# One transfer and one buffer for the B and C rows of a scan step, read from alternating rows in memory

## The chip, the cores and the metric

The kernel runs on all 8 cores of one Trainium2 chip, one sequence of the batch on each; the cores exchange nothing. The metric is the time on the device in microseconds (us) of the slowest core.

## The reference, cut to what matters

Each core computes one block of a network for one sequence of 512 tokens with 128 channels: a layer norm with modulation, a selective state-space scan (below), a second layer norm, and a mixture of 16 experts with 2 shared ones. The change touches only how B and C reach the scan.

```python
xs = silu(conv(x_in))                       # 512 x 128
Bm = xs @ B_w.T + B_b                       # 512 x 32: one value per token and state
Cm = xs @ C_w.T + C_b                       # 512 x 32
dt = clip(softplus(xs @ dt_w.T + dt_b), 0.001, 0.2)

def step(state, inp):                       # state: 128 channels x 32 states
    A_bar = exp(dt_t[:, :, None] * A[None])
    B_bar = dt_t[:, :, None] * B_t[:, None, :]
    state = clip(state * A_bar + B_bar * x_t[:, :, None], -10, 10)
    y = einsum('bn,bdn->bd', C_t, state)
```

## The kernel before, in words

**Tiling.** The 128 channels lie on the 128 partitions, time along the free axis. The 512 tokens are two halves of TB = 256, each half four chunks of CHUNK = 64. The 32 states go in NG = 5 groups of 6, 7, 7, 6, 6. A *step* is one group in one half (steps 0 to 9); a *unit* u is one chunk of one step (units 0 to 39, four to a step, k = u mod 4). Units 0 to 19 are the first half; beside units 20 to 39 run the experts of the first half.

**One unit.** ScalarE fills a PSUM bank with exponentials (`exp`, L795) and an SBUF ring IV with inverse ones (`inv`, L809). GpSimd multiplies the chunk of B in place with U (`ub`, L451) and the chunk of C in place with IV (`wc`, L462). VectorE forms the scan's input from B (`d`, L985), sets the start value (`seed`, L975), scans (`scan`, L991) and multiplies the result of the unit before with C (`prod`, L1001, in place into C). TensorE sums those products over the states (`ysum`, L585), one f32 matmul per state and range of columns. The order of all these on every engine is one list written by `schedule()`; each engine walks the list and runs its own items. VectorE's order in unit 2 is `d` 2, `seed` 2, `prod` 0, `scan` 2, `prod` 1. GpSimd's order at the start is `ub` 1, `ub` 2, `ub` 3, `wc` 0, `wc` 1, `wc` 2, `ub` 4, `wc` 3, `ub` 5, `wc` 4. The B of unit 0 doesn't come from memory: TensorE makes it on the chip (L566, L569).

**How B and C reach the 128 partitions.** TensorE forms B and C of a half with two matmuls (`steps`, L559 and L560) into 64 rows of PSUM, rows 0 to 31 B and 32 to 63 C. VectorE adds the bias `bcb` (64 x 1, made by L900 and L901) and writes BC (L924). SyncE stores the 64 rows to a DRAM tensor `bc_rows` (L382) and waits for the store. Then it reads, for each step, the n rows of B and the n rows of C back, each as one transfer broadcast to all partitions (`rows`, L373 to L378): 768 KB each for 6 states, 896 KB for 7. B has a ring of three buffers Bt, C a ring of three buffers Ct. The six transfers of steps 0 to 2 are issued one after the other right behind the first store (B0, C0, B1, C1, B2, C2). Then the list decides: `load_b` of step s+2 stands in unit k = 0 of step s and waits until all `d` of step s-1 are done; `load_c` of step s+2 stands in unit k = 3 and waits for `ysum_done` of step s-1. SyncE's queue also carries the store of the second half (behind the first six loads), the bias columns of the experts (`load_bias`), one transfer of expert weights per unit from unit 4 on (`load_w`, 386 KB, 18 in all) and, in the second half, the gate rows. SyncE goes through them in order, so a waiting one holds the ones behind it.

**The input side.** SyncE loads the constants in three transfers (L364); the second, `ld_c1`, holds the weights of B and C, the third, `ld_c2`, comes with the b2 rows. GpSimd makes small tables (L438, L441, L442). TensorE transposes the normed input (L547), waits for ScalarE's hT (L749) and does the input projection (L550, L551). ScalarE copies it to XC (L753), VectorE does the convolution (L911, L914), ScalarE the SiLU (L758), and `steps(0)` follows.

Of the kernel before, what the change touches and what calls it, by code (L numbers as in the profile page):

```python
# [6 lines left out]
F32 = mybir.dt.float32  # L7
# [8 lines left out]
P = 128  # L16
# [33 lines left out]
BRING = CRING = 3  # L50
# [25 lines left out]
def schedule():  # L76
# [117 lines left out]
def build(nc, x, consts, wmod, wexp, b2, out):  # L194
    items = schedule()
    with ExitStack() as ctx:
# [42 lines left out]
        bcb = sb("bcb", 1)  # L239
# [22 lines left out]
        with ExitStack() as ring:  # L262
            def rows_of(name, count):
                return [ring.enter_context(nc.sbuf_tensor(f"{name}{i}", [P, GM * TB], F32)) for i in range(count)]

            Bt, Ct, IV = rows_of("Bt", BRING), rows_of("Ct", CRING), rows_of("IV", IRING)
# [13 lines left out]
        B0_PS = F[1][:, 0:SIZES[0] * CHUNK]  # L280
        XC_PARTS = [slice(0, TB + 2 * KW), slice(TB + 2 * KW, T)]
# [26 lines left out]
        names = """g_first clipped c0_ready saved seed_ready shift_ready experts_set ld_x ld_ct ld_id ld_c1 ld_c2 ld_m1 ld_m2 dve_own act_own mexp_set d_set xc_set var_ready rstd_ready  # L308
# [8 lines left out]
        b_loaded = [sem(f"b_loaded{i}") for i in range(BRING)]  # L317
        w_loaded = [sem(f"w_loaded{e}") for e in range(NE)]
        c_loaded = [sem(f"c_loaded{i}") for i in range(CRING)]
# [42 lines left out]
        def _(sp):  # L362
# [54 lines left out]
        def _(pool):  # L417
# [14 lines left out]
            def inv_std(n, w):  # L432
# [6 lines left out]
                           cst("ident").rearrange("p (u g l) -> p g u l", g=G, l=DL)).then_inc(s("order_ready"), 1)  # L439
            pool.wait_ge(s("ld_c2"), 32)  # L440
# [94 lines left out]
        def _(pe):  # L535
# [16 lines left out]
            pe.wait_ge(s("ld_c1"), 16)  # L552

            def steps(b):
# [4 lines left out]
                mm(BC_PS[b][0:N, :], cst("wb")[:, 0:N], cols, start=True, stop=True)  # L559
                mm(BC_PS[b][N:2 * N, :], cst("wc")[:, 0:N], cols, start=True, stop=True).then_inc(s("bc_ps"), 1)  # L560
# [312 lines left out]
        def _(dve):  # L873
# [26 lines left out]
            own(V.tensor_copy(bcb[0:N, :], col(B_B, slice(0, N))))  # L900
            own(V.tensor_copy(bcb[N:2 * N, :], col(C_B, slice(N, 2 * N))))  # L901
# [18 lines left out]
            def steps(b):  # L920
# [3 lines left out]
                V.tensor_scalar(blk(BC, b), BC_PS[b][0:2 * N, :], bcb[0:2 * N, :], None, ALU.add  # L924
# [33 lines left out]
            for what, i in items:  # L958
# [20 lines left out]
                elif what == "d":  # L979
# [5 lines left out]
                    V.tensor_tensor(d, e, chunk(Bt[step % BRING], n, k) if i else d, ALU.mult).then_inc(s("d_done"), 1)  # L985
# [10 lines left out]
                elif what == "prod":  # L996
# [3 lines left out]
                    r = chunk(Ct[step % CRING], n, k)  # L1000
# [213 lines left out]
```

## Time and profile before

| what | us |
|---|---|
| runs of the kernel | 243.41 median of 3 (242.98 to 245.37) |
| the profiled execution, its own time | 245.28 |
| span of its slowest core (core 6), first to last instruction | 243.5 |
| spans of the eight cores, 0 to 7 | 238.3, 239.2, 241.8, 241.4, 238.1, 240.6, 243.5, 240.2 |
| busy on core 6: VectorE, TensorE, ScalarE, GpSimd | 194.4, 182.9, 154.4, 139.6 |

All times in the text are counted from the start of the span. Names of engines in rows: PE is TensorE (PEld its weight loads), DVE VectorE, ACT ScalarE, POOL GpSimd, SP SyncE; SPq is SyncE's queue issuing a DMA. An f32 matmul shows as two records. "Granted clock" is the share of full speed that TensorE was given; 0.50 is 1.2 GHz and 1.00 is 2.4 GHz. KB in the rows counts 1024 bytes.

### The profile page before, as it was taken

What the parts mean: (1) busy time and instruction counts of PE and PEld (TensorE: products, weight loads), DVE (VectorE), ACT (ScalarE), POOL (GpSimd) and SP (SyncE); (2) the same over time, 40 slices, a digit from 0 to 9 for tenths busy, and PEclk for the clock granted to TensorE, in tenths of its full rate; (3) what the DMA queues carried; (4) which work ended last, traced back from release to release, by engine and by line L of the source; (5) the groups of instructions that cost most, each with busy time, mean ns of one, the idle gap of its engine ahead of it and who ended that gap; (6) DMA issues with size and microseconds to landing.
All of it is one profiled execution on the core that took longest, in us unless ns stands there. A gap on an engine that the chain in (4) does not pass through costs nothing.

```text
span 243.5 us, 3865 instructions; the slowest of 8 cores (238.1 to 243.5 us)
## 1 busy us (share of the span) xinstructions
PE 182.9 (75%) x1130; PEld 163.5 (67%) x1130; DVE 194.4 (80%) x371; ACT 154.4 (63%) x437; POOL 139.6 (57%) x154
## 2 busy tenths in 40 slices
PE   0785042553361699788999999999788699999993
PEld 0544042553251697677988788888687599999993
DVE  2468599999999998777999999999968357566665
ACT  2377899988786868465779786787609722423340
POOL 4200776889996933631977597969862014545500
PEclk9999659555578555979999999999999859999999
DMA  6308997699999999704243802620000000000000
GB/s 157 88 11 171 209 265 230 73 252 311 278 286 239 284 308 289 242 0 90 73 122 24 280 26 34 161 46 22 0 3 1 0 0 24 0 0 3 3 3 22
DMA packets 11205, 28.18 MB, mean 116 GB/s; under 512 B 3344, under 2 KB 5808, under 8 KB 11184
## 3 DMA queue, kind: packets, MB, share of 16 engines
q1 hardware_dynamic: 10576, 26.92, 41.8%
q10 hardware_dynamic: 608, 1.01, 1.8%
q8 instruction: 9, 0.15, 0.3%
q14 instruction: 12, 0.10, 0.2%
HBM read 27.52 MB, written 0.41 MB: 115 GB/s over the span
## 4 chain that ended last, share of the span: by engine, by line
PE 29%; POOL 20%; DVE 16%; issue 16%; DMA 11%; ACT 5%; SPq 0%; POOLq 0%; DVEq 0%; ACTq 0%
DMA Ct<-bc_rows 7%; POOL Ct L462 6%; POOL Bt L451 6%; DVE e L991 6%; PE y_sum L585 5%; PE e L642 3%; PE f L609 3%; PE y_sum L642 3%; PE f L604 3%; ACT W1H L831 3%; PE f L605 3%; POOL S L530 3%; PE f L615 2%; DMA GR<-gate_rows 2%; DMA X<-in_x 2%
## 5 line engine op out<-in xcount | busy, mean ns | idle before, releaser
L585 PE MATMUL y_sum<-Ct,y_order 128*128 128x128 f32 (+1 forms) x280 | 50.3, 343 | 39.4 <-DVE Ct L1001 39.4
L585 PEld LDWEIGHTS y_sum<-Ct,y_order 128*128 128x128 f32 x280 | 47.5, 252 | 43.2 <-DVE Ct L1001 30.5
L795 ACT ACTIVATE e<-CC,absA 128x128 f32<-128x128 f32 x217 | 65.6, 354 | 9.8 <-DVE Ct L1001 8.0
L991 DVE TENSOR_TENSOR_SCAN e<-DD,e 128x774 f32<-128x774 f32 (+1 forms) x34 | 63.6, 1870 | 0.3
L462 POOL TENSOR_TENSOR Ct<-Ct,IV 128x384 f32<-128x384 f32 (+1 forms) x40 | 42.1, 1054 | 17.8 <-ACT IV L809 16.3
L451 POOL TENSOR_TENSOR Bt<-Bt,U 128x384 f32<-128x384 f32 (+1 forms) x39 | 41.4, 1064 | 15.2 <-DMA Bt<-bc_rows 15.2
L615 PE MATMUL f<-h2T,WE 128*128 128x256 f32 x144 | 37.9, 386 | 0.0
L520 POOL TENSOR_TENSOR W1L<-WE,W1H 128x512 fp32r<-128x512 f32 x16 | 20.5, 1283 | 26.4 <-DVE HID L1091 19.8
L867 ACT ACTIVATE S<-f,WE 128x256 f32<-128x256 f32 x36 | 15.1, 470 | 29.4 <-PE f L609 29.4
L809 ACT ACTIVATE IV<-CC,negA 128x256 f32<-128x256 f32 x64 | 28.9, 496 | 0.5 <-ACT gT L849 0.5
L642 PE MATMUL y_sum<-WE,HID 128*128 128x128 f32 x208 | 27.9, 277 | 0.7 <-DVE HID L1086 0.5
L642 PEld LDWEIGHTS y_sum<-WE,HID 128*128 128x128 f32 x208 | 25.4, 192 | 1.6 <-DVE HID L1086 0.9
L615 PEld LDWEIGHTS f<-h2T,WE 128*128 128x128 f32 x144 | 25.1, 194 | 2.1
L1001 DVE TENSOR_TENSOR Ct<-e,Ct 128x384 f32<-128x384 f32 (+1 forms) x34 | 19.8, 582 | 5.2 <-POOL Ct L462 2.4
L530 POOL TENSOR_TENSOR S<-S,GR 128x512 f32<-128x512 f32 x16 | 20.3, 1272 | 6.0 <-DMA GR<-gate_rows 4.1
L864 ACT ACTIVATE S<-f 128x512 f32<-128x512 f32 x18 | 10.7, 597 | 17.2 <-PE f L615 16.1
L612 PE MATMUL f<-bsel,brows 100*128 100x256 f32 x72 | 17.8, 330 | 4.1 <-DVE HID L1086 2.8
L985 DVE TENSOR_TENSOR DD<-e,Bt 128x384 f32<-128x384 f32 (+1 forms) x33 | 19.0, 576 | 1.7 <-ACT f L795 1.7
L612 PEld LDWEIGHTS f<-bsel,brows 100*128 100x128 f32 x72 | 11.4, 194 | 9.3 <-DVE HID L1086 7.3
L604 PE MATMUL f<-h2H,W1H 128*128 128x256 f32 x54 | 15.9, 314 | 1.7 <-ACT h2H L825 1.7
L605 PE MATMUL f<-h2H,W1L 128*128 128x256 f32 x54 | 15.0, 297 | 0.0
L831 ACT CAST W1H<-WE 128x512 fp32r<-128x512 f32 x18 | 9.8, 611 | 6.8 <-PE y_sum L585 6.8
(209 smaller groups left out, 304.3 us busy)
## 6 DMA issues: line engine op xcount, KB each, us to landing
WE<-in_wexp SPq DMA_DIRECT2D x18, 386.0 KB, 15.1
Bt<-bc_rows SPq DMA_DIRECT2D x6, 768.0 KB, 8.1
Ct<-bc_rows SPq DMA_DIRECT2D x6, 768.0 KB, 11.9
Bt<-bc_rows SPq DMA_DIRECT2D x4, 896.0 KB, 14.1
Ct<-bc_rows SPq DMA_DIRECT2D x4, 896.0 KB, 14.8
GR<-gate_rows SPq DMA_DIRECT2D x12, 128.0 KB, 3.5
GR<-gate_rows ACTq DMA_DIRECT2D x1, 512.0 KB, 4.7
cs<-in_consts SPq DMA_DIRECT2D x1, 336.0 KB, 3.9
```

Source lines behind the costliest of these rows:

```text
L451: gp.tensor_tensor(r, r, u.unsqueeze(1).broadcast_to([P, n, CHUNK]), ALU.mult).then_inc(s("ub_done"), 1)
L462: gp.tensor_tensor(r, r, chunk(IV[step % IRING], n, k), ALU.mult).then_inc(s("wc_done"), 1)
L530: gp.tensor_tensor(t, t, gate_tile(n).unsqueeze(1).broadcast_to([P, MH, TB]), ALU.mult).then_inc(s("sg_ready"), 1)
L585: last = mm(YSA[:, cols], y_order[:, :], Ct[step % CRING][:, j * TB + cols.start:j * TB + cols.stop], start=first and j == 0, stop=False, ...
L604: mm(to[m], W1H[e][:, part[m]], h2H[:, :], start=m == 0, stop=False, skip_group_check=True)
L605: mm(to[m], W1L[e][:, part[m]], h2H[:, :], start=False, stop=False, skip_group_check=True)
L612: mm(to[m], brows[1 if c0 else 0][0:KB, :], bsel[0:KB, e * MH + m:e * MH + m + 1].broadcast_to([KB, TB]), start=m == 0, stop=False, skip_g ...
L615: last = mm(to[m], W[e][:, part[m]], h2T[b][:, :], start=False, stop=m == MH - 1, skip_group_check=True)
L642: last = mm(to[:, j * D:(j + 1) * D], HID[x % 2][:, m * TB + j * P:m * TB + (j + 1) * P], W[e][:, 2 * H + m * D:2 * H + (m + 1) * D], star ...
L795: last = A(eb(i)[:, j * SEG + 1:(j + 1) * SEG].rearrange("p (t w) -> p t w", w=2), c, ACT.Exp, scale=absA[:, n0 + j:n0 + j + 1])
L809: A(IV[step % IRING][:, j * TB:(j + 1) * TB], blk(CC, b), ACT.Exp, scale=negA[:, FIRST[g] + j:FIRST[g] + j + 1]).then_inc(s("inv_done"), 1)
L991: own(V.tensor_tensor_scan(e, DD[i % 2][:, 0:n * SEG], e, 0.0, ALU.subtract, ALU.min))
```

## The change

B and C get one ring of three buffers, BCt, twice as wide. In a buffer the rows alternate: B of state 0, C of state 0, B of state 1, and so on. To make the rows alternate in memory too, the 64 columns of the weights of B and C are interleaved into one table `wbc`, so that one matmul gives B and C alternating; the bias is brought into the same order by a small matmul with an interleaved identity, `alternate`, and a new `bcb2`. The step's rows are then one contiguous stretch, read by one transfer of 1,536 KB or 1,792 KB. The first loads are three transfers, the rest seven; each waits for `ysum_done` of the step that used the buffer, and it stands in unit k = 2 of the list. The number of bytes, the stores, the scan's operations and their order on VectorE, GpSimd, ScalarE and TensorE are the same otherwise.

```diff
-        if k == 0:
-            out += [("load_b", step + BRING - 1)] * (BRING <= step + BRING - 1 < STEPS)
-        if k == KC - 1:
-            out += [("load_c", step + CRING - 1)] * (CRING <= step + CRING - 1 < STEPS)
+        if k == 2:
+            out += [("load_rows", step + RING - 1)] * (RING <= step + RING - 1 < STEPS)
...
-            Bt, Ct, IV = rows_of("Bt", BRING), rows_of("Ct", CRING), rows_of("IV", IRING)
+            BCt, IV = rows_of("BCt", RING, 2), rows_of("IV", IRING, 1)
...
+        BCB_PS = EB[1][0:2 * N, 1023:1024]
...
+        def b_chunk(step, n, k, kind=0):
+            return BCt[step % RING][:, 0:2 * n * TB].rearrange("p (n w t) -> p n w t", w=2, t=TB)[:, :, kind, k * CHUNK:(k + 1) * CHUNK]
+        def c_chunk(step, n, k):
+            return b_chunk(step, n, k, 1)
...
-            for i in range(BRING):
-                rows(i, 0, Bt[i]).then_inc(b_loaded[i], 16)
-                rows(i, N, Ct[i]).then_inc(c_loaded[i], 16)
+            for i in range(RING):
+                load_rows(i)
...
-                if what == "load_b":
-                    sp.wait_ge(s("d_done"), KC * (i - BRING + 1))
-                    rows(i, 0, Bt[i % BRING]).then_inc(b_loaded[i % BRING], 16)
-                elif what == "load_c":
-                    sp.wait_ge(s("ysum_done"), i - CRING + 1)
-                    rows(i, N, Ct[i % CRING]).then_inc(c_loaded[i % CRING], 16)
+                if what == "load_rows":
+                    sp.wait_ge(s("ysum_done"), i - RING + 1)
+                    load_rows(i)
...
(GpSimd, between the y_order copy and the experts table)
+            pool.wait_ge(s("ld_c1"), 16)
+            for kind, w in enumerate(("wb", "wc")):
+                gp.tensor_copy(alternate[:, kind::2], cst("ident")[:, kind * N:(kind + 1) * N]).then_inc(s("alternate_ready"), 1)
+                gp.tensor_copy(wbc[:, kind::2], cst(w)[:, 0:N]).then_inc(s("wbc_ready"), 1)
...
(GpSimd, ub and wc: both now wait for the one transfer)
-                    pool.wait_ge(b_loaded[step % BRING], 16 * (step // BRING + 1))
-                    r = chunk(Bt[step % BRING], n, k)
+                    pool.wait_ge(bc_loaded[step % RING], 16 * (step // RING + 1))
+                    r = b_chunk(step, n, k)
...
(TensorE, between the transposes and the input projection)
+            pe.wait_ge(s("alternate_ready"), 2)
+            pe.wait_ge(s("bcb_set"), 2)
+            mm(BCB_PS, alternate[0:2 * N, :], bcb[0:2 * N, :], start=True, stop=True).then_inc(s("bcb_ps"), 1)
...
-                mm(BC_PS[b][0:N, :], cst("wb")[:, 0:N], cols, start=True, stop=True)
-                mm(BC_PS[b][N:2 * N, :], cst("wc")[:, 0:N], cols, start=True, stop=True).then_inc(s("bc_ps"), 1)
+                mm(BC_PS[b][0:2 * N, :], wbc[:, :], cols, start=True, stop=True).then_inc(s("bc_ps"), 1)
...
(VectorE, ahead of the convolution)
+            dve.wait_ge(s("bcb_ps"), 1)
+            own(V.tensor_copy(bcb2[0:2 * N, :], BCB_PS))
+            own.wait()
```

## Rows read from the trace of the kernel before

**Rows 1.** Busy time of each engine by stretch, core 6 (columns as named)

```profile
core 6: us, PE busy (x) PEld busy (x) DVE busy (x) ACT busy (x) POOL busy (x), PEclk, DMA share, GB/s
...
20.00:30.00 10.00, 1.60 (x12) 1.35 (x10) 6.69 (x12) 9.29 (x30) 3.85 (x5) 0.78 0.97 202
30.00:40.00 10.00, 4.50 (x24) 4.05 (x24) 9.48 (x14) 9.22 (x30) 6.62 (x8) 0.70 1.02 273
40.00:50.00 10.00, 3.35 (x14) 3.06 (x14) 9.68 (x13) 9.97 (x32) 8.38 (x8) 0.64 0.60 124
```

**Rows 2.** Waits of POOL, core 6 (total us, times, longest us)

```profile
POOL Bt L451 <- DMA Bt<-bc_rows: 15.2, 2, 14.7
...
POOL Ct L462 <- DMA Ct<-bc_rows: 1.5, 1, 1.5
```

**Rows 3.** One piece of the chain that ended last, core 6 (start, us, what)

```profile
19.06 16.81 DMA Ct<-bc_rows
```

**Rows 4.** Timeline of core 6, 17 to 39 us (start, us, engine, line, operation)

```profile
17.72 0.35 SPq L378 DMA_DIRECT2D Bt<-bc_rows  x1
...
24.67 2.90 POOL L451 TENSOR_TENSOR Bt<-Bt,U 128x384 f32<-128x384 f32 x3 [14.70 <-DMA Bt<-bc_rows]
25.61 3.68 ACT L809 ACTIVATE IV<-CC,negA 128x256 f32<-128x256 f32 x9
25.76 0.56 DVE L985 TENSOR_TENSOR DD<-e,Bt 128x384 f32<-128x384 f32 x1 [1.71 <-ACT f L795]
...
29.05 2.90 POOL L462 TENSOR_TENSOR Ct<-Ct,IV 128x384 f32<-128x384 f32 x3 [1.48 <-DMA Ct<-bc_rows]
30.07 0.56 DVE L1001 TENSOR_TENSOR Ct<-e,Ct 128x384 f32<-128x384 f32 x1 [1.34 <-POOL Ct L462]
30.57 1.77 DVE L991 TENSOR_TENSOR_SCAN f<-DD,f 128x774 f32<-128x774 f32 x1
...
36.01 0.63 DVE L985 TENSOR_TENSOR DD<-e,Bt 128x448 f32<-128x448 f32 x1
...
38.51 1.13 POOL L462 TENSOR_TENSOR Ct<-Ct,IV 128x448 f32<-128x448 f32 x1 [2.86 <-ACT IV L809]
```

**Rows 5.** Tile Ct, core 6: transfers C0 and C1, issue and landing

```profile
L378 SPq DMA_DIRECT2D Ct<-bc_rows x1: 432/432/432, 18.1 to 18.1; - x1
...
DMA to landing us min/median/max: 10.8/10.8/10.8
...
L378 SPq DMA_DIRECT2D Ct<-bc_rows x1: 1661/1661/1661, 19.1 to 19.1; - x1
...
DMA to landing us min/median/max: 16.8/16.8/16.8
```

**Rows 6.** Core 6, input side: timeline rows, then the transfer ld_c1

```profile
9.64 2.07 PE L550 MATMUL f<-hT,cs 128*128 128x264 f32 x4 [0.66 <-ACT hT L749]
9.71 0.26 POOL L442 TENSOR_TENSOR bsel<-cs 128x36 fp32r<-128x36 f32 x1
...
20.54 0.50 PE L576 MATMUL f<-sct,wmod_sb 128*128 128x1 f32 x4
...
L364 SPq DMA_DIRECT2D cs<-in_consts x1: 328/328/328, 4.7 to 4.7; - x1
...
DMA to landing us min/median/max: 3.9/3.9/3.9
```

**Rows 7.** Core 6: transfer C5 (tile Ct), and the first use of B5 (timeline)

```profile
L378 SPq DMA_DIRECT2D Ct<-bc_rows x1: 327/327/327, 69.8 to 69.8; - x1
...
DMA to landing us min/median/max: 14.1/14.1/14.1
...
82.89 0.99 POOL L451 TENSOR_TENSOR Bt<-Bt,U 128x384 f32<-128x384 f32 x1
```

**Rows 8.** Busy time by stretch, core 6: weights and rows together; second half

```profile
54.00:73.00 19.00, 8.30 (x40) 7.62 (x40) 17.38 (x27) 14.92 (x49) 18.43 (x26) 0.58 0.98 295
...
120.00:140.00 20.00, 19.40 (x130) 16.89 (x130) 19.58 (x27) 16.19 (x50) 14.43 (x13) 1.00 0.56 150
```

**Rows 9.** Timeline of POOL, core 4, the fastest: its first wc

```profile
27.30 2.90 POOL L462 TENSOR_TENSOR Ct<-Ct,IV 128x384 f32<-128x384 f32 x3 [3.13 <-ACT IV L809]
```

More of the change, by code:

```diff
@@ L49 @@
 SEG = 2 * CHUNK + 1
-BRING = CRING = 3
+RING = 3
 IRING = 2
@@ L238, in build @@
         kap = sb("kap", NB * KC)
-        bcb = sb("bcb", 1)
+        bcb, bcb2 = sb("bcb", 1), sb("bcb2", 1)
+        wbc, alternate = sb("wbc", 2 * N), sb("alternate", 2 * N)
         BC = sb("BC", T, F32, 2 * N)
@@ L262, in build, with rows_of @@
         with ExitStack() as ring:
-            def rows_of(name, count):
-                return [ring.enter_context(nc.sbuf_tensor(f"{name}{i}", [P, GM * TB], F32)) for i in range(count)]
-            Bt, Ct, IV = rows_of("Bt", BRING), rows_of("Ct", CRING), rows_of("IV", IRING)
+            def rows_of(name, count, kinds):
+                return [ring.enter_context(nc.sbuf_tensor(f"{name}{i}", [P, GM * kinds * TB], F32)) for i in range(count)]
+            BCt, IV = rows_of("BCt", RING, 2), rows_of("IV", IRING, 1)
         for e in range(DEDICATED, NE):
@@ L306, in build @@
         GD = nc.dram_tensor("gate_rows", (E, TB), F32).ap()
[L308 removed]
+        names = """wbc_ready alternate_ready bcb_set bcb_ps g_first clipped c0_ready saved seed_ready shift_ready experts_set ld_x ld_ct ld_id ld_c1 ld_c2 ld_m1 ld_m2 dve_own act_own mexp_set d_set xc_set var_ready rstd_ready
             xn_ready xg_done sct_ready mod_ps modr_ps modc_ready hT_ps hT_ready inp_ps xc_ready z_ready
@@ L316, in build @@
         sems = {n: sem(n) for n in names}
-        b_loaded = [sem(f"b_loaded{i}") for i in range(BRING)]
+        bc_loaded = [sem(f"bc_loaded{i}") for i in range(RING)]
         w_loaded = [sem(f"w_loaded{e}") for e in range(NE)]
-        c_loaded = [sem(f"c_loaded{i}") for i in range(CRING)]
         g_loaded = [sem(f"g_loaded{i}") for i in range(GRING)]
@@ L371, in _, with load_rows @@
             sp.dma_start(b2_sb[:, :], b2).then_inc(s("ld_c2"), 16)
-            def rows(step, row0, tile):
+            def load_rows(step):
                 b, g = divmod(step, NG)
                 n0, n = FIRST[g], SIZES[g]
-                r0 = b * 2 * N + row0 + n0
-                src = BCD[r0:r0 + n, :].rearrange("n t -> (n t)")
-                return sp.dma_start(tile[:, 0:n * TB], src.unsqueeze(0).broadcast_to([P, n * TB]))
+                r0 = 2 * (b * N + n0)
+                src = BCD[r0:r0 + 2 * n, :].rearrange("n t -> (n t)")
+                sp.dma_start(BCt[step % RING][:, 0:2 * n * TB], src.unsqueeze(0).broadcast_to([P, 2 * n * TB])
+                             ).then_inc(bc_loaded[step % RING], 16)
             def store_rows(b):
@@ L459, in _ @@
                     pool.wait_ge(s("inv_done"), inverses_before(step + 1))
-                    pool.wait_ge(c_loaded[step % CRING], 16 * (step // CRING + 1))
-                    r = chunk(Ct[step % CRING], n, k)
-                    gp.tensor_tensor(r, r, chunk(IV[step % IRING], n, k), ALU.mult).then_inc(s("wc_done"), 1)
+                    pool.wait_ge(bc_loaded[step % RING], 16 * (step // RING + 1))
+                    r = c_chunk(step, n, k)
+                    gp.tensor_tensor(r, r, inverse(IV[step % IRING], n, k), ALU.mult).then_inc(s("wc_done"), 1)
                 elif what == "seeds":
@@ L552, in _ @@
             pe.wait_ge(s("ld_c1"), 16)
+            pe.wait_ge(s("wbc_ready"), 2)
             def steps(b):
@@ L585, in y_sum @@
                     last = mm(YSA[:, cols], y_order[:, :],
-                              Ct[step % CRING][:, j * TB + cols.start:j * TB + cols.stop],
+                              BCt[step % RING][:, (2 * j + 1) * TB + cols.start:(2 * j + 1) * TB + cols.stop],
                               start=first and j == 0, stop=False, skip_group_check=True)
@@ L898, in _ @@
             V.engine_nop().then_inc(s("modc_ready"), 1)
-            own(V.tensor_copy(bcb[0:N, :], col(B_B, slice(0, N))))
-            own(V.tensor_copy(bcb[N:2 * N, :], col(C_B, slice(N, 2 * N))))
+            V.tensor_copy(bcb[0:N, :], col(B_B, slice(0, N))).then_inc(s("bcb_set"), 1)
+            V.tensor_copy(bcb[N:2 * N, :], col(C_B, slice(N, 2 * N))).then_inc(s("bcb_set"), 1)
             dve.wait_ge(s("ld_c1"), 16)
             V.tensor_scalar(absA[:, :], cst("alog_d"), -5.0, 2.0, ALU.max, ALU.min).then_inc(s("abs_in"), 1)
+            dve.wait_ge(s("bcb_ps"), 1)
+            own(V.tensor_copy(bcb2[0:2 * N, :], BCB_PS))
+            own.wait()
             def conv(b):
@@ L923, in steps @@
                     dve.wait_ge(s("dt_ps"), b + 1)
-                V.tensor_scalar(blk(BC, b), BC_PS[b][0:2 * N, :], bcb[0:2 * N, :], None, ALU.add
+                V.tensor_scalar(blk(BC, b), BC_PS[b][0:2 * N, :], bcb2[0:2 * N, :], None, ALU.add
                                 ).then_inc(s("bc_ready"), 1)
@@ L984, in _ @@
                         dve.wait_ge(s("ub_done"), i)
-                    V.tensor_tensor(d, e, chunk(Bt[step % BRING], n, k) if i else d, ALU.mult).then_inc(s("d_done"), 1)
+                    V.tensor_tensor(d, e, b_chunk(step, n, k) if i else d, ALU.mult).then_inc(s("d_done"), 1)
                 elif what == "scan":
@@ L999, in _ @@
                     own.wait()
-                    r = chunk(Ct[step % CRING], n, k)
+                    r = c_chunk(step, n, k)
                     V.tensor_tensor(r, segs(eb(i), n)[:, :, 2:SEG:2], r, ALU.mult).then_inc(s("prod_done"), 1)
```

2 lines of the change are left out of this document (1 added, 1 removed).

## The prediction

> **What bounds the kernel now.** I read the busy times by stretch first. From 20 to 30 us VectorE is busy only 6.69 us of 10 while the DMA engines are full (share 0.97, 202 GB/s); from 30 us on VectorE is at 9.48 and then 9.68 of 10 [rows 1]. So the scan is bound by VectorE once it runs, and there is one gap ahead of it. What stands in that gap? The waits of GpSimd say it: 14.7 us in one piece for a Bt transfer, and 1.5 us for a Ct transfer [rows 2]. The timeline puts them in order. `ub` 1 starts at 24.67, when B0 has landed; `ub` 1 to 3 take 2.90 us; then GpSimd idles 1.48 us until C0 has landed, and `wc` 0 starts at 29.05. VectorE idles 1.34 us for it, does `prod` 0 at 30.07 and `scan` 2 at 30.57 [rows 4]. From `scan` 2 on, VectorE has next to nothing to wait for, so the start of `scan` 2 sets the rest of the scan: whatever moves that start moves the end.
>
> One trap: the chain that ended last runs for 16.81 us through a Ct transfer issued at 19.06 [rows 3]. That is C1, landed at 19.06 + 16.8 = 35.9 [rows 5], and the first use of it is `wc` 4 at 38.51, which waited for ScalarE's IV [rows 4]. C1 has 2.6 us to spare; the transfer that decides is C0.
>
> **The first step's rows (the main term).** Before, B0 and C0 were two transfers. B0, issued at 17.72, let GpSimd start at 24.67, and its three `ub` ran while C0 was still on its way. C0 landed at 18.1 + 10.8 = 28.9 [rows 4, 5]. After, `ub` 1 and `wc` 0 wait for the same transfer of 1,536 KB. It carries what B0 and C0 carried together, with nothing ahead of it in the queue, on DMA engines that were full in this stretch [rows 1]. So I take it to land where C0 landed, at 28.9. What was hidden beside C0 then comes behind it. Step by step on core 6:
> - `ub` 1 starts 0.14 us after the landing (29.05 - 28.91, as `wc` 0 did), at 29.05.
> - `wc` 0 stood behind three `ub` and took a third of 2.90: 2.90 + 0.97 = 3.87 us to its end, and `prod` 0 can follow at 32.9 at the earliest.
> - VectorE is the longer way. Before, from the start of `ub` 1 (24.67) it was 1.09 us to `d` 1 (25.76). Then follow `seed` 1 and `scan` 1 (1.77 us), `d` 2, `seed` 2. With `d` 1 at 29.05 + 1.09 = 30.14, `scan` 1 starts some 0.67 us later at 30.8, `d` 2 and `seed` 2 end at about 33.0 and `prod` 0 starts at about 33.2 instead of 30.07. `scan` 2 starts 0.50 us behind it (30.57 - 30.07), at 33.7.
> - The shift is 33.7 - 30.57 = 3.15 us.
>
> Bounds of this term. If the merged transfer landed at 24.5, as B0 did, `wc` 0 would still need IV: six of the nine inverses, 25.61 + 6 x 0.41 = 28.1 [rows 4], so `prod` 0 at 29.1 and `scan` 2 at 29.6, that is -1.0 us. If it landed as late as C1 did (35.9), it would be +10; nothing speaks for that, since C1 had two further transfers ahead. I take 28.9 because the bytes are the same, with 1 us to either side.
>
> Does a later engine give it back? No: ScalarE's `exp` 3 waits for `prod` 0 and shifts too; from 40 to 50 us ScalarE is busy 9.97, VectorE 9.68 [rows 1]. There is no idle time downstream of the gap that the shift could be taken from. In the first half GpSimd's later waits are for IV (38.51, 2.86 us [rows 4]), and IV shifts with the rest. On core 4, the fastest, `wc` 0 waited for IV and not for C0 [rows 9]; there the loss is smaller, but the slowest core sets the time.
>
> **The second and third transfer.** The new BC1 should land where C1 did, at 35.9 [rows 5]. `ub` 4 then starts at 36.1 and ends at 37.2. GpSimd's queue before it is busy until 29.05 + 2.90 + 2.90 = 34.9. It is needed by `d` 4, before at 36.01 [rows 4], now at 39.2. That is 2 us of cover: cost 0, and if BC1 came 3 us late, 1 us.
>
> **The input side.** Four copies on GpSimd wait for `ld_c1`, which lands at 4.7 + 3.9 = 8.6. The nearest row for one is L442, 128x36 in 0.26 us [rows 6]. The third one frees TensorE: 8.6 + 3 x 0.26 = 9.4. TensorE's projection waited for hT until 9.64 anyway. The added matmul has one column; L576 shows two such in 0.50 us, 0.25 us each [rows 6], so it ends at 9.65 to 9.7, with a margin for its wait perhaps 9.9. I take +0.2 us, between 0 and +0.9 (copies of 0.4 us each and a matmul that isn't overlapped at all). This delay goes through the convolution, the store and the transfers one to one. The new copy of `bcb2` and its wait on VectorE stand in its idle time ahead of the convolution: nothing. One matmul of 64 columns in place of two of 32: VectorE takes the result only behind its own convolution: nothing, at most 0.1 either way. The last `ub`, `wc`, `d`, `prod` and matmuls read the same runs of 64 or 128 values with another step between states: nothing, bounded by 0.02 us on each of 40 units, +0.8 at worst.
>
> **The later transfers.** B5 was issued when the `d` were done; now both wait for the sums, and BC5 stands in the queue ahead of the weights of unit 11. C5 is the nearest row: issued at 69.8, landed 14.1 us later at 83.9, behind a full queue [rows 7] (share 0.98, 295 GB/s [rows 8]). BC5 waits for the same sum (69.8 + 3.3 = 73.1), and has one weight transfer less ahead of it (386 KB, about 1.3 us at that rate). With the queue still full it lands at 82.6; if the queue ran dry in between, up to 3.3 us later, 85.9. The first `ub` of step 5 ran at 82.89 and shifts to 86.2 [rows 7]. So the cover shrinks from about 6 us to between 0.3 and 3.6: cost 0, at worst some +1. Steps 3, 4 and 6 have the same pattern with a little more room; in the second half the DMA engines are at a share of 0.56 [rows 8] and I count nothing. Ten issues fewer on SyncE are worth nothing, since it waits most of the time. The second store still lies behind the same bytes, so the weights start when they did.
>
> **The sum.** 3.15 + 0.2 = 3.35 us, all on the path. The profiled execution was 245.28 (span 243.5): 248.6 for it. It lies 1.87 us above the median of the runs shown, so I put the same shift on the median: 243.41 + 3.3 = 246.7 us.
>
> **Rivals.**
> - *The larger transfer is quicker.* Suppose it goes at the rate of the mixed stretch, 295 GB/s [rows 8], instead of 1,573,000 bytes in 11.2 us, 140 GB/s. That is 5.3 us plus about 2 us ahead of the first byte: landed at 25.0. Then `wc` 0 waits for IV and `scan` 2 starts at 29.6 to 29.7, -0.9 us; with the input side -0.7: 242.7 us. It decides once the landing is before 25.9. For it: 202 GB/s in 20 to 30 us is low beside 273 and 295 with equally full DMA engines, and larger pieces could help. Against: six transfers stood queued back to back, so a fixed cost per transfer was already overlapped, and the stretch was full. Not slower: 12%. The Trainium skill, "DMA: Bandwidth & Descriptors", section "Bandwidth", says to batch transfers to 1 MiB or more for over three quarters of the peak; 768 KB lies below and 1,536 KB above, and by that rule this rival would hold. The trace doesn't bear it out where transfers queue: the DMA share was 0.97 with the small ones.
> - *Part is given back.* The loss at the gap is under 3 us because the landing comes a little earlier, or a stall later closes: 1.2 to 2.3 us in all, 244.6 to 245.7. 20%.
> - *A late row transfer.* BC1 or BC5 comes after its use, so that the shift of 3.3 has 1 to 2.5 us added: 247.9 to 249.2. For it: the cover of BC5. Against: bytes and order are nearly the same. 13%.
> - *The forecast,* 245.8 to 247.8 us: 55%.
>
> **How the numbers follow.** A measurement of this kernel can tell about 1%, 2.4 us, from no change. Slower by more than that, above 245.85: forecast and late transfer, less their edges, 0.63. Within 1%: first and second rival and the edge, 0.34. Faster by over 1%: 0.03. Range for 8 in 10: 243.3 to 248.7; the forecast's own is 245.8 to 247.8.
>
> **What the profile after would show.** `ub` 1 starts near 29 us on core 6, 28 to 30 on the cores where `wc` 0 had waited for C0, and `wc` 0 follows 2.9 us later with no wait for a transfer. `scan` 2 starts some 3.3 us later. VectorE's idle time in 20 to 30 us grows by that, and from 35 to 180 us its waits are as before. The projection L550 starts 0 to 0.4 us later. No wait of GpSimd for a BCt transfer beyond the first, or under 1 us. I am wrong if the first `ub` starts before 27 us on the slow cores, if `ub` 12, 16 or 20 wait, or if the shift at `scan` 2 isn't found again at the end.

## The result, and the profile after

| | us |
|---|---|
| before, median of 4 runs beside it | 243.63 (242.98 to 245.37) |
| after, median of 4 runs | 246.01 (245.62 to 246.36) |
| ratio, 95% interval | 1.0106 [1.0076, 1.0136] |
| the profiled execution of after | 245.88 (span 244.0, core 5) |

The change costs 1.1%, 2.4 us; 246.7 had been forecast. Ratios, and the spans called those of the compared runs, leave out executions in a slower state of the chip that comes up whatever the kernel, so a ratio is not quite the quotient of the medians beside it. The first view of after, the span and clock of each core:

```profile
core 0: 243.0 us, clock 0.867
core 1: 242.9 us, clock 0.858
core 2: 241.7 us, clock 0.863
core 3: 241.7 us, clock 0.870
core 4: 241.8 us, clock 0.871
core 5: 244.0 us, clock 0.836
core 6: 243.1 us, clock 0.865
core 7: 240.2 us, clock 0.877
```

Core 6, the slowest before, shows a span 0.4 us shorter than before. That is no gain of the change. Its last scan starts 2.7 us later than before (181.20 against 178.49); the work behind that scan took 65.0 us in the one execution and 61.9 in the other, and on the other cores of both kernels it takes anything between these two. Which core ends last is drawn anew in each execution, and the profiled execution of before lay at the top of its runs. So I compare positions in the stream of work, and means over the eight cores. The mean of the cores' spans over the compared runs is 241.64 us after. For the kernel before it is 239.15, over 24 executions taken beside the experiments below, as the spans of those beside the first comparison were not kept. That is +2.5 us in the mean of all cores, and not on one core alone.

Where it comes from, by stretch, on core 6 (same columns as [rows 1]):

```profile
20.00:30.00 10.00, 0.00 (x0) 0.00 (x0) 4.25 (x9) 9.59 (x30) 0.43 (x1) 0.70 0.95 218
30.00:40.00 10.00, 2.85 (x12) 2.64 (x12) 8.55 (x13) 5.18 (x17) 8.45 (x9) 0.50 0.88 313
40.00:50.00 10.00, 4.98 (x22) 4.63 (x22) 9.68 (x14) 10.00 (x33) 7.45 (x7) 0.67 0.62 140
```

VectorE does 4.25 us of work in 20 to 30 us where it did 6.69 [rows 1], and 8.55 where it did 9.48. From 40 us on it is as full as before, 9.68. GpSimd does nothing until the first transfer lands. Its waits for transfers of rows are one line in place of the two of [rows 2]:

```profile
POOL BCt L458 <- DMA BCt<-bc_rows: 19.6, 1, 19.6
```

The timeline of core 6 (columns as in [rows 4]) shows the order that the prediction described:

```profile
26.02 3.68 ACT L820 ACTIVATE IV<-CC,negA 128x256 f32<-128x256 f32 x9
29.57 2.89 POOL L458 TENSOR_TENSOR BCt<-BCt,U 128x384 f32<-128x384 f32 x3 [19.56 <-DMA BCt<-bc_rows]
30.66 0.56 DVE L999 TENSOR_TENSOR DD<-e,BCt 128x384 f32<-128x384 f32 x1 [6.25 <-POOL BCt L458]
31.14 0.16 DVE L989 TENSOR_TENSOR e<-e,R 128x6 f32<-128x6 f32 x1
31.33 1.77 DVE L1005 TENSOR_TENSOR_SCAN e<-DD,e 128x774 f32<-128x774 f32 x1
32.42 2.90 POOL L469 TENSOR_TENSOR BCt<-BCt,IV 128x384 f32<-128x384 f32 x3
33.02 0.54 DVE L999 TENSOR_TENSOR DD<-f,BCt 128x384 f32<-128x384 f32 x1
33.47 0.16 DVE L989 TENSOR_TENSOR f<-e,R 128x6 f32<-128x6 f32 x1
34.15 0.56 DVE L1015 TENSOR_TENSOR BCt<-e,BCt 128x384 f32<-128x384 f32 x1 [0.52 <-DVE f L989]
34.62 1.76 DVE L1005 TENSOR_TENSOR_SCAN f<-DD,f 128x774 f32<-128x774 f32 x1
...
35.28 1.12 POOL L458 TENSOR_TENSOR BCt<-BCt,U 128x448 f32<-128x448 f32 x1
```

`ub` 1 (L458) starts at 29.57 instead of 24.67, `wc` 0 (L469) follows its three `ub` at 32.42 with no wait of its own, and `scan` 2 (the second L1005) starts at 34.62 instead of 30.57 [rows 4]. Two things in these rows need care. The landing is 0.6 us later than C0's was on this core, and `prod` 0 (L1015) has 0.52 us of idle time ahead of it that is put down to VectorE's own `seed`. The tile row of the transfer, issued at 18.2, against C0's 10.8 [rows 5]:

```profile
L384 SPq DMA_DIRECT2D BCt<-bc_rows x1: 349/349/349, 18.2 to 18.2; - x1
...
DMA to landing us min/median/max: 11.3/11.3/11.3
```

One core is one draw. In the profiled executions of merged first rows (after, after_again, e3, e8, e9), they land between 24.7 and 29.4 us, and another core is early each time. There is an order in it, though. Take the cores as pairs, 0 and 1, 2 and 3, 4 and 5, 6 and 7. In 19 of the 20 pairs one core's first `ub` comes 1.9 to 3.9 us ahead of the other's, and the mean of the two hardly moves (26.5 to 28.0). In 18 of the 20 the early one is the core that had issued the transfer earlier, counted from the start of its own span, by as little as 0.07 us. So about half of the cores are late in each execution. Why it is so, these traces don't show. The start of `scan` 2 on cores 0 to 7:

| | 0 | 1 | 2 | 3 | 4 | 5 | 6 | 7 | mean |
|---|---|---|---|---|---|---|---|---|---|
| before | 29.12 | 30.00 | 29.60 | 30.72 | 28.82 | 31.18 | 30.57 | 29.28 | 29.91 |
| after | 30.81 | 33.46 | 30.99 | 33.12 | 33.33 | 32.78 | 34.62 | 31.00 | 32.51 |

The mean moves by 2.60 us, and the start of the last scan by 2.46 (177.31 to 179.77), as the mean span. Nearly all of it passes straight through: on cores 0 and 7 each scan from there to the end is 1.6 to 1.7 us later than before. Two places between 90 and 120 us make exceptions.

The first looks like time given back. The 20th and 21st scan, with `scan` 2 as the first (90 to 100 us), start 5.6 us apart on all cores before, and 4.93 on cores 3, 4 and 6 of after. Before, on core 6, VectorE waited there for a sum of TensorE:

```profile
92.71 0.42 DVE L1017 SCALAR_TENSOR_TENSOR yg<-y_sum,ZG 128x256 f32<-128x256 f32 x1 [0.59 <-PE y_sum L585]
```

After, on core 6, it found the sum ready:

```profile
96.06 0.41 DVE L1031 SCALAR_TENSOR_TENSOR yg<-y_sum,ZG 128x256 f32<-128x256 f32 x1
```

That is 0.7 us on three of eight cores, 0.26 in the mean. Is it the change's doing? The same 4.93 stands on 10 of 40 cores in the profiled executions of the five kernels that have no late `scan` 2 (before, e2, e4, e6, e7), and on 22 of 56 in the seven executions that have it. The difference is too small to count on.

The second is why core 5 ends last and not core 6. In 104 to 112 us core 5 was granted 0.63 and core 6 1.00 (busy times by stretch, columns as in [rows 1]):

```profile
104.00:112.00 8.00, 6.24 (x23) 5.46 (x23) 5.31 (x18) 5.56 (x19) 3.88 (x4) 0.63 0.03 11
```

and right behind it VectorE of core 5 waits for an expert's result, made by TensorE and passed on by ScalarE, where core 6 waited 0.81 us:

```profile
115.60 0.69 DVE L1086 SCALAR_TENSOR_TENSOR S<-S,f 128x512 f32<-128x512 f32 x1 [2.84 <-ACT S L875]
```

2.0 us more than core 6: enough to undo the 1.8 us by which its `scan` 2 was ahead. This too falls on kernels with and without the loss: 3 of 40 cores and 4 of 56. The seven are the cores that were granted 0.61 to 0.71 in 104 to 112 us; they take 149.1 to 149.3 us from `scan` 2 to the last scan. The 81 cores with a granted clock of 1.00 there take 146.5 to 147.4, and the eight between (0.79 to 0.88) 146.9 to 148.1. So the change moves the start, and these times behind it come up in any kernel.

### The profile page after: what moved, and what is told of

Same layout as the page of the kernel before. It is cut to its first block, busy times and chain, and to the rows that moved or that the text cites. A ratio compares the mean times of both kernels' runs of the same rounds, so it can differ in the third digit from the quotient of the medians.

```text
span 244.0 us, 3858 instructions; the slowest of 8 cores (240.2 to 244.0 us)
## 1 busy us (share of the span) xinstructions
PE 182.8 (75%) x1128; PEld 162.6 (67%) x1128; DVE 194.2 (80%) x372; ACT 154.5 (63%) x437; POOL 140.1 (57%) x158
## 4 chain that ended last, share of the span: by engine, by line
PE 35%; POOL 19%; DVE 17%; issue 16%; DMA 6%; ACT 5%; POOLq 0%; DVEq 0%; ACTq 0%
DVE e L1005 7%; POOL BCt L469 7%; PE f L626 6%; POOL BCt L458 6%; PE y_sum L596 6%; PE y_sum L653 4%; DMA BCt<-bc_rows 4%; PE e L653 3%; ACT W1H L842 3%; PE f L620 3%; PE f L615 3%; PE f L616 3%; PE f L623 2%; POOL S L537 2%; DMA X<-in_x 1%
## 5 line engine op out<-in xcount | busy, mean ns | idle before, releaser
L596 PE MATMUL y_sum<-BCt,y_order 128*128 128x128 f32 (+1 forms) x280 | 52.0, 351 | 40.9 <-DVE BCt L1015 40.9
L596 PEld LDWEIGHTS y_sum<-BCt,y_order 128*128 128x128 f32 x280 | 49.0, 258 | 44.9 <-DVE BCt L1015 29.1
L806 ACT ACTIVATE e<-CC,absA 128x128 f32<-128x128 f32 x217 | 65.6, 354 | 12.3 <-DVE BCt L1015 10.4
L1005 DVE TENSOR_TENSOR_SCAN e<-DD,e 128x774 f32<-128x774 f32 (+1 forms) x34 | 63.6, 1869 | 0.3
L469 POOL TENSOR_TENSOR BCt<-BCt,IV 128x384 f32<-128x384 f32 (+1 forms) x40 | 42.0, 1053 | 19.0 <-ACT IV L820 19.0
L458 POOL TENSOR_TENSOR BCt<-BCt,U 128x384 f32<-128x384 f32 (+1 forms) x39 | 41.3, 1062 | 17.6 <-DMA BCt<-bc_rows 17.6
L626 PE MATMUL f<-h2T,WE 128*128 128x256 f32 x144 | 38.8, 393 | 0.0
L653 PE MATMUL y_sum<-WE,HID 128*128 128x128 f32 x208 | 27.8, 277 | 0.7 <-DVE HID L1100 0.5
L626 PEld LDWEIGHTS f<-h2T,WE 128*128 128x128 f32 x144 | 25.6, 198 | 2.2
L1015 DVE TENSOR_TENSOR BCt<-e,BCt 128x384 f32<-128x384 f32 (+1 forms) x34 | 19.8, 581 | 4.3 <-POOL BCt L469 1.1
L999 DVE TENSOR_TENSOR DD<-e,BCt 128x384 f32<-128x384 f32 (+1 forms) x33 | 19.0, 576 | 5.1 <-POOL BCt L458 5.1
L875 ACT ACTIVATE S<-f 128x512 f32<-128x512 f32 x18 | 10.8, 598 | 17.5 <-PE f L626 16.0
L615 PE MATMUL f<-h2H,W1H 128*128 128x256 f32 x54 | 14.9, 298 | 1.7 <-ACT h2H L836 1.7
L1086 DVE SCALAR_TENSOR_TENSOR S<-S,f 128x512 f32<-128x512 f32 x18 | 12.2, 676 | 2.8 <-ACT S L875 2.8
```

Of the source, the lines that this page charges most:

```text
L458: gp.tensor_tensor(r, r, u.unsqueeze(1).broadcast_to([P, n, CHUNK]), ALU.mult).then_inc(s("ub_done"), 1)
L469: gp.tensor_tensor(r, r, inverse(IV[step % IRING], n, k), ALU.mult).then_inc(s("wc_done"), 1)
L596: last = mm(YSA[:, cols], y_order[:, :], BCt[step % RING][:, (2 * j + 1) * TB + cols.start:(2 * j + 1) * TB + cols.stop], start=first and ...
L615: mm(to[m], W1H[e][:, part[m]], h2H[:, :], start=m == 0, stop=False, skip_group_check=True)
L626: last = mm(to[m], W[e][:, part[m]], h2T[b][:, :], start=False, stop=m == MH - 1, skip_group_check=True)
L653: last = mm(to[:, j * D:(j + 1) * D], HID[x % 2][:, m * TB + j * P:m * TB + (j + 1) * P], W[e][:, 2 * H + m * D:2 * H + (m + 1) * D], star ...
```

## The experiments

The theory: the loss is the hidden `ub` work that now stands behind the landing of C0. The rivals: the input side; the later freeing of B's buffers; the larger transfer itself. All results in one table, "first `ub`" and "`scan` 2" as means over the eight cores of the profiled execution, "span" as the mean of the cores' spans over the compared runs (before: 239.15 beside after_again, e1, e2 and e4, and used for after too; 239.30 beside e3, e5, e6 and e7). e8 and e9 have one execution each and stand at the end of this part:

| kernel | ratio, 95% interval | first `ub` | `scan` 2 | span |
|---|---|---|---|---|
| before | | 23.64 | 29.91 | 239.15, 239.30 |
| after | 1.0106 [1.0076, 1.0136] | 27.45 | 32.51 | 241.64 |
| after_again | 1.0138 [1.009, 1.0187] | 27.12 | 32.19 | 242.53 |
| e1_wait_c0 | 1.0107 [1.0072, 1.0143] | 27.78 | 32.48 | 241.84 |
| e2_late_free | 1.0008 [0.9963, 1.0053] | 23.42 | 29.65 | 239.43 |
| e3_laid_out | 1.0133 [1.0085, 1.0182] | 26.76 | 31.45 | 241.40 |
| e4_split_first | 0.9984 [0.994, 1.0027] | 23.43 | 29.69 | 239.57 |
| e5_b1_ahead | 1.0188 [1.0133, 1.0243] | 23.36 | 32.84 | 242.53 |
| e6_c0_halves | 1.0044 [1.001, 1.0077] | 22.98 | 29.58 | 239.71 |
| e7_b0_less | 1.0023 [0.9979, 1.0066] | 24.03 | 29.78 | 239.33 |

**after_again**, the changed kernel once more in the set of the experiments.

> The changed kernel, timed again beside the parts. Main theory (what stood hidden beside C0 comes behind the merged transfer): 1.010 to 1.014 times the kernel before, as scan 2 of the profiled cores started 1.4 to 4.5 us later, 2.6 us in the mean. Rival (noise and the TensorE clock of one core): the ratio falls to within 1.005.

248.0 against 244.04. The interval overlaps that of the first comparison.

**e1_wait_c0: the wait alone, in the kernel before.**

```diff
                     pool.wait_ge(b_loaded[step % BRING], 16 * (step // BRING + 1))
+                    if step == 0:
+                        pool.wait_ge(c_loaded[0], 16)
```

> The kernel before, with one wait more: the ub of step 0 wait for C0 as well as for B0. No transfer, buffer or table is changed. Main theory: this alone gives the whole loss. C0 landed 18.1 + 10.8 = 28.9 us in the kernel before on core 6, so ub 1 starts near 29, scan 2 near 33.7 (+3.15 there, +1.0 to +3.15 over the cores), and the time is 2.3 to 3.2 us longer, ratio 1.010 to 1.013. Rival (the loss comes from the input side or from the buffers that are freed as a whole): scan 2 later, but ratio under 1.004, since a shift at the start is taken back downstream.

246.28 us, 1.0107. One wait, with the six small transfers and everything else of before, costs as much as the whole change. GpSimd on core 6:

```profile
28.48 2.90 POOL L453 TENSOR_TENSOR Bt<-Bt,U 128x384 f32<-128x384 f32 x3 [18.33 <-DMA Ct<-bc_rows]
31.34 2.90 POOL L464 TENSOR_TENSOR Ct<-Ct,IV 128x384 f32<-128x384 f32 x3
```

**e4_split_first: the change without that wait.** The tables are laid out ahead (as in e3). The first group of each half keeps its B rows in front of its C rows, and step 0 comes as two transfers with a semaphore each; the other nine steps keep one transfer and one buffer.

```diff
+                if step == 0:
+                    for half, done in ((0, bc_loaded[0]), (1, s("c0_loaded"))):
+                        src = BCD[half * n:(half + 1) * n, :].rearrange("n t -> (n t)")
+                        sp.dma_start(BCt[0][:, half * n * TB:(half + 1) * n * TB],
+                                     src.unsqueeze(0).broadcast_to([P, n * TB])).then_inc(done, 16)
+                    return
...
+                    if step == 0:
+                        pool.wait_ge(s("c0_loaded"), 16)
                     r = c_chunk(step, n, k)
```

> The changed kernel, with two edits. The weights of C's table and the bias come already interleaved from the host's layout (no copies on GpSimd, no bias matmul), and in the first group of each half the rows lie as six of B, then six of C, so that step 0 can be read by two transfers with a semaphore each; all other steps keep one transfer and one buffer. Main theory: ub 1 starts again near 21 to 25 us, scan 2 near where it was before, ratio to the kernel before 0.997 to 1.003. Rival (merged transfers and the shared ring cost by themselves in the steady stretch): ratio stays at 1.005 or more.

244.33, 0.9984: the loss is gone. On core 6 B0 landed early, and `wc` 0 waited for IV:

```profile
21.87 2.90 POOL L462 TENSOR_TENSOR BCt<-BCt,U 128x384 f32<-128x384 f32 x3 [12.59 <-DMA BCt<-bc_rows]
27.64 2.91 POOL L475 TENSOR_TENSOR BCt<-BCt,IV 128x384 f32<-128x384 f32 x3 [2.87 <-ACT IV L822]
```

With e1 this closes the main question from both sides. Put in alone, the wait costs 1.07%. Taken out of the merged kernel with its tables laid out (e3, 1.0133, below), by splitting step 0 alone, it leaves no loss, though nine larger transfers and the shared ring are still there.

**e2_late_free: only the later loading.** In the kernel before, both transfers of a step stand at k = 2 and wait for the sums.

```diff
-        if k == 0:
+        if k == 2:
             out += [("load_b", step + BRING - 1)] * (BRING <= step + BRING - 1 < STEPS)
-        if k == KC - 1:
             out += [("load_c", step + CRING - 1)] * (CRING <= step + CRING - 1 < STEPS)
...
-                    sp.wait_ge(s("d_done"), KC * (i - BRING + 1))
+                    sp.wait_ge(s("ysum_done"), i - BRING + 1)
```

> The kernel before, with the loads of B and C of steps 3 to 9 both in unit k = 2 of the list and both waiting for the sums of the step three back, still as two transfers into two buffers. This is the part 'freed as a whole' alone. Main theory: ratio 0.997 to 1.003, no wait of GpSimd for Bt or Ct beyond the two before. Rival (late freeing costs): waits of GpSimd for Bt of steps 3 to 6, 0.5 us or more in all, and ratio 1.003 or above.

Nothing: 1.0008. GpSimd has as many waits for B on core 6 as in [rows 2], with the same first one, and none for the later loads:

```profile
POOL Bt L450 <- DMA Bt<-bc_rows: 15.9, 2, 14.7
```

**e3_laid_out: the change without its input side.** The host lays the weights and biases of B and C out alternating; the four copies of GpSimd, the small matmul and two of VectorE's three small copies are gone.

```diff
-            for kind, w in enumerate(("wb", "wc")):
-                gp.tensor_copy(alternate[:, kind::2], cst("ident")[:, kind * N:(kind + 1) * N]).then_inc(s("alternate_ready"), 1)
-                gp.tensor_copy(wbc[:, kind::2], cst(w)[:, 0:N]).then_inc(s("wbc_ready"), 1)
...
-            mm(BCB_PS, alternate[0:2 * N, :], bcb[0:2 * N, :], start=True, stop=True).then_inc(s("bcb_ps"), 1)
...
-            V.tensor_copy(bcb[0:N, :], col(B_B, slice(0, N))).then_inc(s("bcb_set"), 1)
-            V.tensor_copy(bcb[N:2 * N, :], col(C_B, slice(N, 2 * N))).then_inc(s("bcb_set"), 1)
...
-            dve.wait_ge(s("bcb_ps"), 1)
-            own(V.tensor_copy(bcb2[0:2 * N, :], BCB_PS))
+            own(V.tensor_copy(bcb2[0:2 * N, :], col(C_B, slice(0, 2 * N))))
```

> The changed kernel without its input side: the interleaved weights and the bias come already in this order from the host's layout, so the four copies on GpSimd, the wait and the small matmul on TensorE and the copy of the bias from PSUM are gone. The merged transfers stay. Main theory: the input side is worth 0 to 0.3 us, so the ratio to the kernel before stays at 1.009 to 1.013, and the first ub starts at 25 to 29.6 us as in the changed kernel. Rival (the input side is a good part of the loss): ratio 1.006 or under.

1.0133: the loss stays, so the input side isn't the bulk of it. An interval of 0.5% to either side can't tell 0.2 us; the positions can. The first matmul of the projection starts at 9.32 us before and 9.30 after, the first row transfer is issued at 17.41 and 17.50 (means over the eight cores). The profile of after says why (core 6):

```profile
9.17 0.21 POOL L446 COPY wbc<-cs 128x32 f32<-128x32 f32 x1
...
9.30 0.35 PE L557 MATMUL e<-bcb,alternate 64*64 64x1 f32 x2
9.34 1.02 ACT L760 ACTIVATE hT<-f,mc 128x264 f32<-128x264 f32 x2 [4.75 <-PE f L554]
...
9.96 0.81 PE L560 MATMUL f<-hT,cs 128*128 128x264 f32 x1 [0.31 <-ACT hT L760]
```

The copies take 0.21 us at a step of 0.15 us, where I had reckoned 0.26 each one behind the other, and the small matmul is over before hT is there. The projection (L560) waited for hT alone.

**e5_b1_ahead: C0 behind one more transfer.** Is it the landing of C0 that counts, as against the chain's C1? In the kernel before, the first transfers go in the order B0, B1, C0, C1, B2, C2.

> The kernel before, with the first transfers in the order B0, B1, C0, C1, B2, C2: C0 has 896 KB more ahead of it, B0 is where it was. This delays wc 0 alone and leaves ub 1 to 3 early. Main theory (the start of scan 2 sets the end, one to one): C0 lands near 32 us instead of 25 to 29.6, scan 2 starts 3 to 3.5 us later on the cores where wc 0 had waited for C0 and 1 to 3 on the others, and the time rises by as much, ratio 1.010 to 1.015. Rival (a shift at the start is partly taken back downstream): ratio less than half of what scan 2's shift gives.

1.0188, at the upper end and beyond it, with an interval that reaches down to 1.0133. `scan` 2 moves by 2.93 us on average, the span by 3.2; so little or nothing is taken back downstream. On core 6:

```profile
33.42 2.89 POOL L465 TENSOR_TENSOR Ct<-Ct,IV 128x384 f32<-128x384 f32 x3 [4.74 <-DMA Ct<-bc_rows]
```

B0 alone ahead is worth nothing if C0 comes late: the gap ends with whichever comes last.

**e6_c0_halves: could C0 be made quicker?** In the kernel before, C0 goes as two halves in time, so that `wc` 0 and `wc` 1 wait for the first half only; its pieces are 512 B instead of 6 KB.

```diff
+                if i == 0:
+                    n = SIZES[0]
+                    for half, done in ((0, c_loaded[0]), (1, s("c0_late"))):
+                        part = slice(half * TB // 2, (half + 1) * TB // 2)
+                        sp.dma_start(Ct[0][:, 0:n * TB].rearrange("p (n t) -> p n t", t=TB)[:, :, part],
+                                     BCD[N:N + n, part].unsqueeze(0).broadcast_to([P, n, TB // 2])).then_inc(done, 16)
```

> The kernel before, with C0 in two transfers, tokens 0 to 127 and then 128 to 255, each with its semaphore; wc 0 and wc 1 wait for the first alone. Its pieces are 512 bytes long instead of 6 KB. Main theory: the first half lands 2 us ahead of where C0 did, wc 0 is then bound by ScalarE's inverses (27.3 to 28.1 us), scan 2 starts at 28.8 to 29.7 on all cores, and the kernel is 0.3 to 1.0 us faster than before, ratio 0.996 to 0.999. Rival (short pieces go more slowly): the first half lands no earlier than C0 did, or B1 is late for ub 4, ratio 1.000 or above.

The gain that I had expected isn't there: 1.0044, slower if anything. `wc` 0 waited for IV on seven of the eight cores, as it had on three before, so C0 was no longer last; but `scan` 2 came only 0.3 us earlier on average. And on four cores B1 was now late, by 2.6 to 2.95 us, on core 0 most. Core 0:

```profile
29.20 2.94 POOL L471 TENSOR_TENSOR Ct<-Ct,IV 128x384 f32<-128x384 f32 x3 [0.70 <-ACT IV L818]
35.09 1.13 POOL L458 TENSOR_TENSOR Bt<-Bt,U 128x448 f32<-128x448 f32 x1 [2.95 <-DMA Bt<-bc_rows]
```

The span rose by 0.4 us. How much of that is B1 I did not separate.

**e7_b0_less: fewer bytes in B0.** `ub` 0 doesn't need the first 64 tokens of B0; left out, the pieces are 768 B instead of 6 KB. The first chunk of B0 is not read by anything.

```diff
+                    sp.dma_start(Bt[0][:, 0:n * TB].rearrange("p (n t) -> p n t", t=TB)[:, :, CHUNK:TB],
+                                 BCD[0:n, CHUNK:TB].unsqueeze(0).broadcast_to([P, n, TB - CHUNK])).then_inc(b_loaded[0], 16)
```

> The kernel before, with B0 loaded without its first 64 tokens, which nothing reads (the B of unit 0 is made on the chip): 576 KB instead of 768 KB, in pieces of 768 bytes instead of 6 KB. Main theory: B0 and C0 land 0.7 to 1 us earlier, scan 2 starts up to 0.8 us earlier on the cores that waited for C0, ratio 0.997 to 1.000. Rival (short pieces go more slowly): B0 lands no earlier than before (21.3 to 25.3 us), ratio 1.000 or above.

1.0023, no difference. A quarter of the bytes less made B0 land no earlier (first `ub` at 24.03 against 23.64 on average).

**e8_dve_stream and e9_pool_tables: the 0.37 us ahead of `prod` 0.** From `scan` 1 to `scan` 2 it is 3.28 to 3.30 us on all eight cores of the changed kernel, in both profiled executions, and 2.92 to 2.93 us in e1 and e3, where the same operations follow the same late landing. e8 is e3 with VectorE's two small copies and a wait put back; e9 is the changed kernel without them and without the small matmul, with GpSimd's four copies kept.

```diff
(e8, against e3)
+            V.tensor_copy(bcb[0:N, :], col(B_B, slice(0, N))).then_inc(s("bcb_set"), 1)
+            V.tensor_copy(bcb[N:2 * N, :], col(C_B, slice(N, 2 * N))).then_inc(s("bcb_set"), 1)
+            dve.wait_ge(s("bcb_set"), 2)
             own(V.tensor_copy(bcb2[0:2 * N, :], col(C_B, slice(0, 2 * N))))
```

> The laid-out kernel with two small copies and one wait put back into VectorE's list ahead of the convolution (the copies go into a tile that nobody reads). In the changed kernel the starts of scan 1 and scan 2 lie 3.30 us apart on every core, with 0.52 us of idle time ahead of prod 0; in the laid-out kernel 2.92 us. Theory 1, the place of the instructions in VectorE's own stream: the 3.30 us come back here, on all cores, though neither the tables made on the chip nor the small matmul are there. Theory 2, something of GpSimd's tables or of the matmul's bank: it stays 2.92. No time can tell 0.37 us; the interval is what is read.

> The changed kernel with GpSimd's four copies and the interleaved table as they are, but the bias in the new order from the host, so that VectorE makes one small copy instead of three and has no wait ahead of it, and the small matmul is gone. Theory 1 (VectorE's stream): scan 1 to scan 2 falls to 2.92 us on all cores. Theory 2a (GpSimd's copies or table): it stays 3.30. Theory 2b (the matmul's bank): 2.92 as well, but then the kernel with the copies put back has 2.92 too.

e8 has 3.28 to 3.30 us on all eight cores, e9 2.92 to 2.93. Core 6 of e8:

```profile
31.97 0.16 DVE L980 TENSOR_TENSOR f<-e,R 128x6 f32<-128x6 f32 x1
32.66 0.56 DVE L1006 TENSOR_TENSOR BCt<-e,BCt 128x384 f32<-128x384 f32 x1 [0.53 <-DVE f L980]
```

and core 6 of e9:

```profile
32.22 0.16 DVE L983 TENSOR_TENSOR f<-e,R 128x6 f32<-128x6 f32 x1
32.48 0.56 DVE L1009 TENSOR_TENSOR BCt<-e,BCt 128x384 f32<-128x384 f32 x1
```

So 0.37 us of the gap in the changed kernel hang on what VectorE's list holds some 25 us earlier. The tables, the matmul and the layout have no part in it. It isn't the two small copies by themselves either: e1 makes them too (L902, L903) and has 2.92. What the kernels with the longer gap have in common is three small copies of the bias and a wait there; e1 has two copies, e3 and e9 one. Whether the number of instructions counts, their place or the wait, these runs don't show. The one time of each (248.37 and 247.59 beside 243.2) can't tell 0.37 us.

## Why the prediction came out as it did

*What bounds.* Right: e1 and e4 show that the start of `scan` 2 sets the end (mean shift 2.57 and -0.22 us, span +2.7 and +0.4; ratios 1.0107 and 0.9984). The trap in [rows 3] was one: the chain named a transfer that had 2.6 us to spare, for e1 has the whole loss with C1 issued where it was. No run delays C1 alone.

*The main term.* The way of reckoning held, the size was off: 3.15 us forecast, 2.60 measured as a mean over the cores. Three parts make that up.
- The forecast was worked out on core 6, where C0 decided. On cores 0, 4 and 7 `wc` 0 had waited for IV, so there was less to lose. The row of core 4 [rows 9] had shown it, and I set it aside because "the slowest core sets the time". But the slowest core is drawn by landing and clock anew in each execution, so the mean counts. The steps behind the landing were sized right: from the first `ub` to `scan` 2 the prediction has 33.7 - 29.05 = 4.65 us, and e1 has 4.70 in the mean. The same reckoning with the mean landing of C0 before, 27.8, gives 27.8 + 0.14 + 4.65 = 32.6, less 29.91: 2.7 us.
- The landing was 0.5 us earlier in the mean, 27.3 against 27.8 (and 27.0 in after_again); on core 6 0.6 us later. "It lands where C0 landed" was nearly right for the mean and not for a core: on core 2 `ub` 1 started at 25.92, where C0 had let `wc` 0 start at 28.07. By the prediction's own sign ("wrong if the first `ub` starts before 27 us on the slow cores") this step fails there, and in after_again on cores 2 and 6 (25.01 and 25.47). Core 5 (27.72) misses the forecast of 28 to 30.
- The 0.37 us ahead of `prod` 0 were not foreseen: 2.7 - 0.5 + 0.37 = 2.6 us. That the result lies so near the reckoning with means is in part luck, as these two nearly cancel.

*The input side.* The step that failed: +0.2 us forecast, 0 to 0.1 measured (the first row transfer is issued at 17.50 against 17.41). The four copies overlap, at 0.15 us apart, and the projection waits for hT alone, so it starts where it did (9.32 and 9.30 in the mean).

*The later transfers.* As forecast, 0. The profile of after has no wait for a BCt transfer behind the first on core 6; the largest found on any core was 0.65 us, for BC1, where VectorE had work. All waits behind the first, in this and the other merged kernels, are for BC1. e2 confirms the later freeing by itself.

*The rivals.* "The larger transfer is quicker" does not hold in the size that it needed: the mean landing is 27.3, and it decides below 25.9. Three cores had it just below that (first `ub` at 25.74 to 25.94), but so had core 2 of e1 with small transfers (25.80, behind C0). Something of it is there, though: from the issue of the first to the landing of the last of the same bytes it is 10.1 to 10.4 us with 768 KB per transfer (means over the cores in before, e1 and e2) and 9.35 to 9.8 with 1,536 KB (after, after_again, e3, e8, e9). That is some 0.8 us less, 7%, and the wait that comes with it costs more. Whether the larger transfer does it or its longer pieces (12 KB for 6 KB) no run separates. The rule of the Trainium skill, "DMA: Bandwidth & Descriptors", section "Bandwidth", is to batch to 1 MiB or more; this case bears it out weakly, by these 0.8 us, and not as a gain of the kernel. "Part is given back" came true in its first half: the mean landing was a little earlier. Behind the gap I had written that there is no idle time to take from, on views that ended at 50 us and began again at 54 and 120; the 0.59 us at 92.71 was such idle time, and on three cores it went. That it went because of the change is not shown, as it goes in the other kernels as well. The time, 246.01, lies just above this rival's range and in the forecast's. "A late row transfer" did not happen.

*The sum.* 3.35 us forecast; 2.4 measured by the medians, 2.5 by mean spans, 2.6 at `scan` 2. The forecast's own range, 245.8 to 247.8, holds 246.01 near its lower end.

## What to carry to other kernels

A merged transfer is waited for as a whole. Before merging two, look at what ran on the first while the second was still on its way: that work moves behind the landing, and its price is read from the timeline once the landing is taken. Where transfers stand queued back to back, merging gives little in return: here some 0.8 us at the landing, against 2.90 us of `ub` work that had run beside the second transfer. And where the slowest core changes from run to run, work the sum out on the mean of the cores, not on the core that happened to be slowest in the profile.

## What the runs showed of the hardware

- With the DMA engines at a share of 0.95 or more (core 6, 20 to 30 us), the landing of the first broadcast rows (first `ub` less 0.14 us) spreads over 20.8 to 25.6 us for B0 and 24.7 to 29.4 us for the merged transfer, from core to core and from one execution to the next of the same kernel. Of two neighbouring cores (0 and 1, 2 and 3, and so on) one is early and one late, 1.9 to 3.9 us apart in 19 of the 20 pairs of the merged kernels.
- The same 1,536 KB took 9.35 to 9.8 us from first issue to last landing as one transfer (five executions) and 10.1 to 10.4 as two (three executions), means over the cores.
- TensorE's granted clock moves even a stream that VectorE bounds: on the seven cores that were granted 0.61 to 0.71 in 104 to 112 us, `scan` 2 to the last scan took 149.1 to 149.3 us, on the 81 cores at 1.00 it took 146.5 to 147.4. On core 5 of after VectorE waited 2.84 us there instead of 0.81.
- Fewer bytes in shorter pieces (768 B for 6 KB) landed no earlier (e7).
- Put into e3, two small copies and a wait of VectorE ahead of the convolution (e8) added 0.37 us of idle time some 25 us later, on all eight cores. The three profiled executions with three small copies and a wait there have it (after, after_again, e8); e1 (two copies), e3 and e9 (one copy) don't.
